# Two-layer graph attention: the tables between the layers laid by three engines, the weighted sources made in layer 1

**Profile.** How to read it: one execution, slowest core, us unless ns; L and a number is a source line. 1 busy time by engine, 2 the same in 40 slices (tenths; PEclk the granted TensorE clock), 3 DMA queues, 4 the chain that set the end, 5 groups by cost and what they waited for, 6 DMA issues and landing times. The chain is left out here.

```text
span 1878.1 us, 28209 instructions
## 1 busy us (share of the span) xinstructions
PE 1789.7 (95%) x10749; PEld 545.0 (29%) x10749; DVE 1669.8 (89%) x1337; ACT 1378.6 (73%) x1443; POOL 1387.3 (74%) x1204
## 2 busy tenths in 40 slices
PE   5899999479999999999999999999999999999997
PEld 3334335422222222222222222222222222222222
DVE  4899997769999999999999999999999999999995
ACT  2899995457777777777777777777777777777774
POOL 0778774357787878787878787878878787878782
PEclk9999999579999999999999999999999999999999
DMA  8899981032343121213121312122222212221111
GB/s 241 296 333 334 325 284 64 20 67 68 81 85 71 59 70 59 69 57 71 58 76 53 80 51 77 51 77 61 67 61 66 71 58 71 59 69 60 46 57 23
DMA packets 176401, 185.32 MB, mean 99 GB/s; under 512 B 24602, under 2 KB 141146, under 8 KB 175864
## 3 DMA queue, kind: packets, MB, share of 16 engines
q1 hardware_dynamic: 154118, 165.94, 30.3%
q10 hardware_dynamic: 22146, 17.57, 2.9%
HBM read 163.69 MB, written 19.78 MB: 98 GB/s over the span
## 5 line engine op out<-in xcount | busy, mean ns | idle before, releaser
L1603 DVE COPY_PREDICATED t_tile<-tables,l_ps 128x1024 f32<-128x1024 int8 x1024 | 1340.7, 1310 | 122.0 <-PE l_ps L1658 15.1
L1458 POOL TENSOR_SCALAR t_tile<-tables,tau_f 128x1024 f32<-128x1024 f32 x1024 | 1128.5, 1114 | 303.8 <-PE l_ps L1672 292.7
L1534 ACT ACTIVATE l_ps<-l_ps 128x1024 f32<-128x1024 f32 x1024 | 1032.4, 1008 | 365.9 <-PE l_ps L1648 343.3
L1672 PE MATMUL l_ps<-t_tile,front 128*64 128x512 f32 x4096 | 1108.4, 620 | 0.0
L1648 PE MATMUL l_ps<-tables 12*128 12x512 bf16 x2048 | 399.0, 387 | 7.1 <-issue 6.0
L1658 PE MATMUL l_ps<-tables 6*128 6x512 bf16 x2048 | 398.4, 386 | 4.2 <-ACT l_ps L1534 3.4
L1648 PEld LDWEIGHTS l_ps<-tables 12*128 12x128 bf16 x2048 | 96.6, 91 | 839.1 <-issue 612.3
L1672 PEld LDWEIGHTS l_ps<-t_tile,front 128*64 128x64 f32 x4096 | 203.2, 135 | 234.2 <-issue 232.5
L510 POOL TENSOR_SCALAR t<-r_bc,tau 128x1024 f32<-128x1024 f32 x128 | 197.6, 1560 | 65.8 <-PE u_ps L661 58.2
L536 DVE SCALAR_TENSOR_TENSOR t<-tp,t 128x1024 f32<-128x1024 bf16 x128 | 149.2, 1217 | 20.5 <-ACT x_one L563 19.2
L563 ACT ACTIVATE x_one<-tp 128x2048 int8<-128x2048 bf16 x64 | 119.5, 1872 | 28.9 <-PE tp L635 28.9
(11 more groups left out here) (190 smaller groups left out, 375.5 us busy)
## 6 DMA issues: line engine op xcount, KB each, us to landing
tables<-in_adj SPq DMA_DIRECT2D x32, 2048.0 KB, 10.4
tables<-codes_t SPq DMA_DIRECT2D x512, 128.0 KB, 2.3
codes_t<-x_one ACTq DMA_DIRECT2D x64, 256.0 KB, 7.2
tables<-r_rows SPq DMA_DIRECT2D x32, 512.0 KB, 10.6
front<-rec_rows SPq DMA_DIRECT2D x30, 256.0 KB, 4.1
tables<-j_rows SPq DMA_DIRECT2D x4, 288.0 KB
xT_sb<-in_xT SPq DMA_DIRECT2D x1, 1024.0 KB, 15.4
out_nodes<-o SPq DMA_DIRECT2D x4, 256.0 KB, 2.6
```

Of the source, the lines that this page charges most:

```text
L1458: nc.gpsimd.tensor_scalar(t_tile[:, n % T_TILES, e, :], r0_rows[:, v % 2, e, :], NEVER, g.tau_f[:, jt, h:h + 1], ALU.min, ALU.max).then_in ...
L1534: nc.scalar.activation(half, half, ACT.Relu, scale=-1.0).then_inc(rectified, 1)
L1603: nc.vector.copy_predicated(t_tile[:, n % T_TILES, e, :], code_tile[:, n % CODE_TILES, :], slot[s % SLOTS1].rearrange("p c k -> p (c k)")) ...
L1672: last = nc.tensor.matmul(acc[e * F:(e + 1) * F, c, :], xw_pair[:, q % 2, jt, e, :], t_tile[:, n % T_TILES, e, c * BANK:(c + 1) * BANK], s ...
```

**Starting point.**

| what | value |
|---|---|
| median of 3 runs | 1878.82 us |
| the profiled execution, its own time | 1879.92 us |
| its span in the profile | 1878.1 us |
| PE busy | 1789.7 us (95%) |
| DVE busy | 1669.8 us (89%) |
| ACT busy | 1378.6 us (73%) |
| POOL busy | 1387.3 us (74%) |
| first instruction of layer 1 on POOL, on PE starts | 385.38 us, 388.41 us |
| PEclk from 400 to 406 us, from 406 to 412 us | 0.51, 1.00 |

**Computes.**

```python
# N = 4096 nodes, 64 features; layer 1 has H = 8 heads and 8 kinds of edge
def _L1_gnn_ref(atom_embeddings, edges, Qw, Qb, Kw, Kb, Vw, Vb, a, Pw, Pb):
    Q = atom_embeddings @ Qw + Qb
    K = atom_embeddings @ Kw + Kb
    V = atom_embeddings @ Vw + Vb
    S1 = jnp.einsum('id,kdh->ikh', Q, A1)      # A1, A2: the halves of a
    S2 = jnp.einsum('jd,kdh->jkh', K, A2)
    kidx = jnp.clip(edges, 0, nb - 1)
    e = S1[rows[:, None], kidx] + S2[rows[None, :], kidx]
    e = jnp.where(valid, jax.nn.leaky_relu(e, negative_slope=0.2), 0.0)
    attn = jax.nn.softmax(e, axis=1)
    out = jnp.einsum('ijh,jhd->ihd', attn, V.reshape(n, h, d)).reshape(n, h * d)
    return out @ Pw + Pb
x = _layernorm(x + _L0_gnn_ref(x, adj, W, a))   # one head, adj masks
x = _layernorm(x + _L1_gnn_ref(x, adj, ...))    # adj (0 or 1) is the kind
```

**Modification.** In `between`, POOL no longer splits all pieces for `wide_j`: it lays the first piece, ACT the second piece for both tables beside its part of `wide_i`, and DVE the third, straight from the remainder in `value`, with four copies (the third piece of heads 0 and 1 in `pieces` is set to zero). The two products that make `xw_pair` for the first pair of heads, one on POOL and one on DVE, leave `between`; DVE makes both at the start of layer 1. The minimum over `yz` and the flag's last steps come after two table copies, and PE turns the flag between the second and third bank of pieces.

```diff
             pool.memset(wide_j[:], 0.0).then_inc(ones_set, 1)
+            pool.memset(pieces[:, :, :, PIECES - 1, 0:2], 0.0).then_inc(ones_set, 1)
...
                                     ALU.add).then_inc(x1_full, 1)
-            pool.wait_ge(ones_set, 3)
+            pool.wait_ge(ones_set, 4)
             for product in range(2):
...
                 spread(nc.gpsimd.tensor_copy, wide_j, product, 2 * product + 1, 0, slice(0, 4, 3), 2)
-                spread(nc.gpsimd.tensor_copy, wide_j, product, 2 * product + 1, 0, slice(5, 6, 1), 1)
-            for piece in range(1, PIECES):
-                pool.wait_ge(first_cut, 2 * piece + 1)
-                for product in range(2):
-                    last = spread(nc.gpsimd.tensor_copy, wide_j, product, 2 * product + 1, piece,
-                                  slice(piece, PRODUCTS - 1 if piece == 1 else piece + 1, 3), PIECES - piece)
+                last = spread(nc.gpsimd.tensor_copy, wide_j, product, 2 * product + 1, 0, slice(5, 6, 1), 1)
             last.then_inc(wide_ready, 1)
-            pool.wait_ge(valuef_done, 4)
-            nc.gpsimd.tensor_tensor(g.xw_pair[:, 0, :, 0, :], x1_one, over_columns(g.w_f[:, :, 0], [P, NT, F]),
-                                    ALU.mult).then_inc(x1_full, 1)
...
             first_step = Chain(dve, first_cut)
-            for step_of, heads in ((first_step, slice(0, 2)), (step, slice(2, H))):
-                part, rest = value[:, :, :, heads], remain[:, :, :, heads]
-                step_of(nc.vector.tensor_copy(pieces[:, :, :, 0, heads], part))
-                step_of(nc.vector.tensor_tensor(rest, part, pieces[:, :, :, 0, heads], ALU.subtract))
-                step_of(nc.vector.tensor_copy(pieces[:, :, :, 1, heads], rest))
-                step_of(nc.vector.tensor_tensor(part, rest, pieces[:, :, :, 1, heads], ALU.subtract))
-                step_of(nc.vector.tensor_copy(pieces[:, :, :, 2, heads], part))
-            dve.sem_inc(pieces_cut, 1)
+            part, rest = value[:, :, :, 0:2], remain[:, :, :, 0:2]
+            first_step(nc.vector.tensor_copy(pieces[:, :, :, 0, 0:2], part))
+            first_step(nc.vector.tensor_tensor(rest, part, pieces[:, :, :, 0, 0:2], ALU.subtract))
+            first_step(nc.vector.tensor_copy(pieces[:, :, :, 1, 0:2], rest))
+            first_step(nc.vector.tensor_tensor(part, rest, pieces[:, :, :, 1, 0:2], ALU.subtract))
+            dve.wait_ge(ones_set, 4)
+            for product in range(2):
+                for side, wide in ((0, wide_i), (1, wide_j)):
+                    row = product * PRODUCTS + (5, 2)[side]
+                    nc.vector.tensor_copy(wide[:, :, :, row], value[:, :, 2 * product + side, 0:2]
+                                          ).then_inc(wide_ready, 1)
+            part, rest = value[:, :, :, 2:H], remain[:, :, :, 2:H]
+            step(nc.vector.tensor_copy(pieces[:, :, :, 0, 2:H], part))
+            step(nc.vector.tensor_tensor(rest, part, pieces[:, :, :, 0, 2:H], ALU.subtract))
+            step(nc.vector.tensor_copy(pieces[:, :, :, 1, 2:H], rest))
+            step(nc.vector.tensor_tensor(part, rest, pieces[:, :, :, 1, 2:H], ALU.subtract))
+            nc.vector.tensor_copy(pieces[:, :, :, 2, 2:H], part).then_inc(pieces_cut, 1)
+            def take_table(n):
+                dve.wait_ge(tables_turned, n + 1)
+                nc.vector.tensor_copy(table_part(n), table_bank(n)).then_inc(tables_by_dve, 1)
+            def take_pieces(n):
+                dve.wait_ge(pieces_turned, n + 1)
+                nc.vector.tensor_copy(g.pieces_t[:, n * 2 * BANK:(n + 1) * 2 * BANK],
+                                      turned[:, n, :]).then_inc(pieces_copied, 1)
+            quiet = float(IT0 * UNIT) / 4.0
             flat = yz[:].rearrange("p s t c -> p (s t c)")
             step(nc.vector.tensor_reduce(reach[:, 0:1], flat, AX.X, ALU.max))
+            take_table(2)
+            take_table(3)
             step(nc.vector.tensor_reduce(reach[:, 1:2], flat, AX.X, ALU.min))
             step(nc.vector.scalar_tensor_tensor(reach[:, 2:3], reach[:, 1:2], -1.0, reach[:, 0:1], ALU.mult, ALU.max))
-            quiet = float(IT0 * UNIT) / 4.0
             nc.vector.scalar_tensor_tensor(reach[:, 3:4], off_max[:], EXP_LIMIT / quiet, reach[:, 2:3], ALU.mult,
                                            ALU.max).then_inc(flag_max, 1)
-            for n in (2, 3, 5):
-                dve.wait_ge(tables_turned, n + 1)
-                nc.vector.tensor_copy(table_part(n), table_bank(n)).then_inc(tables_by_dve, 1)
-            dve.wait_ge(ones_set, 1)
-            dve.wait_ge(valuef_done, 4)
-            step(nc.vector.tensor_tensor(g.xw_pair[:, 0, :, 1, :], x1_one, over_columns(g.w_f[:, :, 1], [P, NT, F]),
-                                         ALU.mult))
+            take_table(5)
+            take_pieces(0)
             dve.wait_ge(flag_turned, 1)
...
             nc.vector.tensor_scalar(g.general[:], off_row[:], EXP_LIMIT, None, ALU.is_gt).then_inc(flag_set, 1)
+            take_pieces(2)
             dve.wait_ge(flag_set, 1)
-            for n in range(0, PB, 2):
-                dve.wait_ge(pieces_turned, n + 1)
-                nc.vector.tensor_copy(g.pieces_t[:, n * 2 * BANK:(n + 1) * 2 * BANK],
-                                      turned[:, n, :]).then_inc(pieces_copied, 1)
...
                 step = Chain(dve, tables_step)
-                dve.wait_ge(x1_full, 3)
                 wide, s12, e_r, e_t, e_c = tables(kinds)
...
-            act.wait_ge(ones_set, 3)
-            for piece in range(PIECES):
-                act.wait_ge(first_cut, 2 * piece + 1)
-                row = (0, 3, 5)[piece]
-                for product in range(2):
-                    last = spread(copy, wide_i, product, 2 * product, piece, slice(row, row + PIECES - piece, 1),
-                                  PIECES - piece)
+            act.wait_ge(ones_set, 4)
+            act.wait_ge(first_cut, 1)
+            for product in range(2):
+                spread(copy, wide_i, product, 2 * product, 0, slice(0, 3, 1), 3)
+            act.wait_ge(first_cut, 3)
+            for product in range(2):
+                spread(copy, wide_i, product, 2 * product, 1, slice(3, 5, 1), 2)
+                last = spread(copy, wide_j, product, 2 * product + 1, 1, slice(1, 5, 3), 2)
             last.then_inc(wide_ready, 1)
...
             last.then_inc(r0_turned, 1)
-            pe.wait_ge(wide_ready, 2)
+            pe.wait_ge(wide_ready, 6)
             for n in range(len(TABLE_BANKS)):
...
                 last.then_inc(tables_turned, 1)
-            pe.wait_ge(flag_max, 1)
-            nc.tensor.transpose(ps[7][0:1, BANK - P:BANK], reach[:, 3:4], g.ident[:]).then_inc(flag_turned, 1)
             pe.wait_ge(pieces_cut, 1)
...
                 last.then_inc(pieces_turned, 1)
+                if n == 1:
+                    pe.wait_ge(flag_max, 1)
+                    nc.tensor.transpose(ps[7][0:1, BANK - P:BANK], reach[:, 3:4], g.ident[:]).then_inc(flag_turned, 1)
             pe.wait_ge(flag_set, 1)
...
             def merged():
+                x1_one = g.x1_one[:].rearrange("p (t c) -> p t c", c=F)
+                for e in range(2):
+                    nc.vector.tensor_tensor(xw_pair[:, 0, :, e, :], x1_one, over_columns(g.w_f[:, :, e], [P, NT, F]),
+                                            ALU.mult).then_inc(xw_ready, 1)
                 for s in range(STEPS1):
...
                         pe.wait_ge(selected, 2 * n + 2)
-                        if jt == 0 and q >= 1:
-                            pe.wait_ge(xw_ready, q)
+                        if jt == 0:
+                            pe.wait_ge(xw_ready, 2 + q)
                     if jt == 0 and v >= 1:
...
```

**Effect.** About level: a run takes 0.15% less time than it did.

| | kernel before | kernel after |
|---|---|---|
| median of 20 runs | 1880.11 us | 1876.91 us |
| ratio to before, 95% interval | | 0.9985 [0.9979, 0.9992] |
| span of the profiled execution | 1878.1 us | 1876.1 us |

The change makes the kernel faster by about 0.15%: 2.8 us by the ratio, 3.2 us by the medians. The forecast was 1874.8 us, 4.0 us faster, and 1871.5 to 1878.5 us.

A forecast was written before the change was run, and what follows sets the result against it. The prediction took the stage between the layers as a serial chain on one core, with everything behind it PE bound. 4.8 - 0.5 - 0.3 = 4.0 us faster gave 1874.8 us, 8 times in 10 between 1871.5 and 1878.5 us.

The forecast's parts named there:

- The stage gives 4.8 us: Stage between the layers: pieces start 4.9 us earlier, near 374.2 us; 4.8 us gained in all.
- the 3.92 us cast: DVE's 768-column cast between the layers: without POOL's product beside it, as 0.71 us at the chain's start, about 3.2 us go.
- the turning of the pieces: End of the stage between the layers: turning the pieces, 3.37 us, and ACT's copies set the end.
- DVE can start like POOL, so the products cost 0.5 us: Start of layer 1: DVE ends its 4.56 us of products at 389.9 us, before 390.88; 0.5 us allowed for later start.
- DVE's 7.35 us without work: Start of layer 1: DVE idle 7.35 us before its first selection, taken as room for 4.56 us of products.
- The way to a loss: Start of layer 1: DVE begins late, products take 4.5 us each, 9 us precede selection; about 1880 us; slower 0.06.
- The clock costs 0.3 us: Granted clock, 0.51 before 406 us and 1.00 after: rising at the same absolute time, it loses 0.3 us on average.
- The sum of 4.0 us: Whole kernel: 4.8 us from the stage, less 0.5 for a later DVE start and 0.3 for the clock.
- faster by over 0.2%: Whole kernel: the outcome of a gain over 0.2%, given a chance of 0.52.
- within 0.2%: Whole kernel: the outcome of a time within 0.2% of before, given a chance of 0.42.

**Why the prediction came near, and where its terms were off.**

**The main cause of the measured 2.8 to 3.2 us.** The stage between the layers gives 4.6 us (from DVE's sign change, its first instruction in the stage that the change leaves as it is, to PE's first tile of layer 1: 24.02 us before, 19.44 us after), and the products, moved to the start of layer 1, take 2.6 us of it back, since they stand ahead of DVE's first selection. That leaves 1.9 us at the first selection (26.49 against 24.55 us). With the products left out the kernel took 1873.26 us, and with the same products made in eight parts beside the selections 1873.79 us, against 1876.91 us with the change as it is and 1880.11 us before. What the times show beyond 1.9 us has no row but the clock's earlier rise.

**The stage gives 4.8 us: near, and in part by luck.** It was 4.58 us. The prediction laid most of it to the 3.92 us cast, held up by POOL's product. That is shown: in the five kernels without POOL's product in the stage the cast takes 0.56 us, and with the products put back it is other casts, of 64 columns, that take 4.13 to 4.20 us beside POOL's 3.82 us. The Trainium skill ("SBUF — State Buffer", SBUF: two separate sides) calls the port pair of DVE and GpSimd "an **exclusive lock**, not a bandwidth split"; these casts end 0.2 to 0.5 us after POOL's product, as a lock has it, though the first of them began 0.14 us ahead of that product and was held all the same. The luck is in the rest. The stage's last copy ended 6.0 us earlier (13.16 against 19.13 us from the sign change), but from there PE needed 6.28 us to its first tile of layer 1 in place of 4.89 us; 0.8 us of that difference lies in its branch into layer 1 (4.22 against 3.41 us). The prediction had the turning of the pieces and PE's way into layer 1 as before, and the two errors cancel but for 0.2 us.

**DVE can start like POOL, so the products cost 0.5 us: wrong.** The step took DVE's 7.35 us without work ahead of its first selection for free time. POOL entered layer 1 at 380.78 us, but DVE at 384.57 us, beside PE at 384.33 us. The products then took 4.95 us, and the first selection came 5.11 us behind PE's start in place of 2.47 us: 2.64 us in place of 0.5 us. The way to a loss that the prediction named, a late start with products of 4.5 us each, held in its first half only: the two took 4.95 us together. Not they but POOL's work beside them was slowed: its first eight bases took 12.92 us in the kernel after and 8.77 us without products. With the products in eight parts, all the work of DVE in place, the time is that without them, so it was the order and not the amount of work that cost.

**The clock costs 0.3 us: wrong in sign for the traced pair.** In the two traces the clock rose near 399.6 us after and near 405.9 us before, 6.3 us apart where PE's starts are 4.1 us apart, and the lead of the kernel after grew by 2.06 us. A later stretch at low clock took 1.51 us of it. The clock's rise varied: in the seven traces it came 12 to 17.5 us behind PE's start in layer 1, latest in the kernel before. From the first selection to layer 1's first reciprocal they take 117.0 to 120.5 us, and 113.0 to 113.5 us less half of the time at low clock. The mean granted clock of whole runs says that this is not the traced pair alone: it was 0.9798 over 28 runs of the kernel before, made beside the experiments, and 0.9816 over the 20 runs after, and 2.8 us less at half clock would raise it by 0.0007 only (an estimate: 2.8 x 0.5 / 1878). What sets the moment of the rise, and so how much of the 2.8 us is the change's own, stays open.

**The sum of 4.0 us** was near the measured 2.8 to 3.2 us by luck: the products' term was 2.1 us too small, and the clock gave back where it was expected to take. The prediction also gave "faster by over 0.2%" a higher chance (0.52) than "within 0.2%" (0.42), where the measured 0.15% lies.

**What no step had seen: neither half works alone.** With only the products moved the ratio to the kernel before was 0.9997 [0.9988, 1.0007], with everything but the products' move 0.9999 [0.9989, 1.0008], and with everything but the table layout 0.9995 [0.9985, 1.0005]; the first selection came 0.2 to 1.3 us later than before in all three. Without the products' move POOL's product holds up the very casts that the new layout waits for. In both kernels with the old layout and the products moved PE took 3.25 and 3.39 us for the branch at the end of `between`, behind the flag (line 244), in place of 0.49 to 0.93 us in the five others, and every engine waited for it. In these two a 16 KB instruction transfer began 0.9 and 1.05 us after the branch did, and the branch ended 2.34 us after the transfer's begin; where the branch took 0.93 us the transfer began 1.45 us ahead of it, and where it took 0.49 us at least 2.46 us ahead. The Trainium skill ("Runtime: NRT & Kernel Launch", Instruction fetch mechanics) has a rule that a taken branch out of the window loaded forces a fetch first; that fits. Why the transfer began so late in these two, and what the old layout has to do with it, stays open.

**What to carry to other kernels.**

Idle time ahead of an engine's first instruction behind a run-time branch is not free time: look when the engine can begin, and give it there only what the next consumer waits for, the rest in parts between the work that follows (here 3 us). Keep a large GpSimd product away from VectorE's short casts, and before crediting one half of a change, run the halves, since each may be held by what the other removes.

**What the runs showed of the hardware that was not expected.**

- Behind the branch into layer 1 (line 235) the engines do not start together. The sequencers branch within 0.3 us, but the branch of PE takes 4.22 us. In the kernel after POOL works from 380.78 us, PE from 384.33 and DVE from 384.57 us.

```profile
L235 DVEq COMPARE_BRANCH  x1: 56/56/56, 379.9 to 379.9; - x1
L235 POOLq COMPARE_BRANCH  x1: 45/45/45, 379.9 to 379.9; - x1
...
L235 PEldq COMPARE_BRANCH  x1: 4222/4222/4222, 380.1 to 380.1; - x1
```

- A GpSimd product of 3.82 us stretched a VectorE cast of 64 columns to 4.17 us, and the other way round VectorE's two products stretched one GpSimd base of the kernel after from 1.11 to 5.27 us (ns, least, median and greatest):

```profile
L1465 POOL TENSOR_SCALAR t_tile<-tables,tau_f x6: 1110/1115/5266, 380.8 to 390.4; 128x1024 f32<-128x1024 f32 x6
```

- The branch behind the flag (line 244) cost PE 0.49 us or 3.3 us, with the same PE instructions ahead of it in the kernel before and in the one with the products moved alone. In all three kernels where it took over 0.5 us it ended 2.34 to 2.38 us after the begin of a 16 KB instruction transfer.
